# Attention scores as four 32-row matmul tiles into four banks at once

## Chip, cores and metric

The kernel runs on one core of a Trainium2 chip. The metric is the device time of one execution in microseconds (us), as the median of several runs. A profile is one further execution, recorded by the hardware profiler.

## What is computed

Eight sequences of 128 tokens by 512 features pass through two gated layers. Each layer adds an attention with the context and a feed-forward part, each scaled by the tanh of a gate. The first attention is an autocorrelation (Fourier tables, the nine strongest delays, a mix); the first feed-forward part is gated by blocks. The change concerns the second attention, which has 16 heads over latents of 32 features:

```python
def _L1_xattn_ref(Q, K, Wq_d, W_qk, Wkv_d, Wv_u):
    C_q = Q @ Wq_d
    C_kv = K @ Wkv_d
    CqWqk = (C_q @ W_qk).reshape(b, n, H, LKV)             # H = 16, LKV = 32
    scores = jnp.einsum('bnhl,bkl->bhnk', CqWqk, C_kv) / jnp.sqrt(LKV)
    attn = jax.nn.softmax(scores, axis=-1)
    V_up = (C_kv @ Wv_u).reshape(b, nkv, H, HD)
    out = jnp.einsum('bhnk,bkhd->bnhd', attn, V_up)
    return out.reshape(b, n, H * HD)
...
x = x + jnp.tanh(g_xattn[0]) * _L0_xattn_ref(_layernorm(x, axis=-1), ctx_4096, ctx_4096)
x = x + jnp.tanh(g_ffn[0]) * _L0_ffn_ref(_layernorm(x, axis=-1), L0_ffn_c1_w, L0_ffn_c2_w, L0_ffn_w1, L0_ffn_w2t)
x = x + jnp.tanh(g_xattn[1]) * _L1_xattn_ref(_layernorm(x, axis=-1), ctx_4096, L1_xattn_Wq_d, ...)
x = x + jnp.tanh(g_ffn[1]) * _L1_ffn_ref(_layernorm(x, axis=-1), L1_ffn_up, L1_ffn_down, L1_ffn_perm)
```

## The kernel before

The work is a pipeline written out by hand. Step t (0 to 9, the function `pipeline`) does the first attention of batch t (part a), the first feed-forward part of batch t-1 (part b) and the second attention of batch t-2 (part c). Steps 2 to 7 hold all three parts; step 8 holds b and c; step 9 holds c of the last batch and, as part d, the second feed-forward part of the first six batches, cut into 12 units (`head_up`, `head_down`, `gelu`). The units of the last two batches follow. Every engine has its own function `step`, a list of calls in a fixed order; each engine runs its list strictly in that order and waits on semaphores (`Signal`; `c_s.upto(s, n)` is "n increments of batch s"). So a wait in front of one instruction holds up everything behind it on that engine.

There are eight accumulation banks of 128 x 512 values. Banks 0 and 1 belong to part a, 4 to 7 to part b, 2 and 3 to part c. Part b works in four chunks: `hidden(q)` (L811) makes 512 columns, the vector engine masks them, `hidden_T(q)` (L822) turns them over, ScalarE copies the result as `hT_hi` (L524), VectorE makes the remainder `hT_lo` (L1239), and `ffn_out(q)` (L827) multiplies hi x hi, hi x lo and lo x hi, in 12 matmuls of 512 columns; only the last four need `hT_lo`.

Part c, the place of the change: `latents` (L848) makes the compressed queries and keys; `queries` (L862) fills `qT`, four groups of 4 heads x 32 features by 128 tokens. ScalarE writes the keys into `ckv` (L539), which is block-diagonal: 128 rows by 4 x 128 columns, zero outside the blocks (L1058). `scores(k)` (L869) is then one fp32 matmul per group k, 128 rows by 512 columns, which gives 4 heads in one bank; in the trace each shows as two records. Groups alternate between banks 2 and 3:

```python
if k >= 2:
    pe.wait_ge(*c_pT.upto(s, k - 1))
pe.matmul(bank[2 + k % 2][:], qT[:, k, :], ckv[:].rearrange("p r t -> p (r t)"), start=True, stop=True)\
```

For each group VectorE takes the maxima (`softmax_shift`, L1188), ScalarE the exponentials, one head at a time (`probs`, L552), TensorE turns the four 128 x 128 blocks over into the same bank (`probs_T`, L879), and ScalarE copies them out (`probs_T`, L563, 0.60 us each), which frees the bank (`c_pT`). `attended` (L883) multiplies by the values, in 16 matmuls with 32 output rows each, so on four tiles of 32 columns of the array.

TensorE's order in a full step, from `hidden(1)` on (L960 to L1003): `scores(0)`, `gate_2(2)`, `scores(1)`, `ffn_out(0)`, `hidden(2)`, `probs_T(0)`, `weights_T` of part a, `probs_T(1)`, `hidden_T(1)`, `gate_2(3)`, `scores(2)`, `scores(3)`, `ffn_out(1)`, `probs_T(2)`, `hidden_T(2)`, `probs_T(3)`, `weight_coefficients` of part a, `attended`. `weights_T` (L772) turns four blocks over into bank 0; `weight_coefficients` (L778) writes banks 1 and 0. ScalarE's order over the same stretch: `probs(0)`, `probs(1)`, `probs_T(0)`, `probs_T(1)`, `hidden_T(1)`, `probs(2)`, `probs(3)`, `weights_T`, `probs_T(2)`, `probs_T(3)`.

Of the kernel before, what the change touches and what calls it, by code (L numbers as in the profile page):

```python
# [11 lines left out]
ALU = mybir.AluOpType  # L12
ACT = mybir.ActivationFunctionType
AX = mybir.AxisListType.X

P = 128
NB = 8
# [7 lines left out]
LQ, LKV, NH, HD = 64, 32, 16, 32  # L25
RG = 4
HG = NH // RG
# [69 lines left out]
def build(nc, x, ctx_v, ctx_t, gates, c1r, c2r_in, w1_in, w2_in, wq_in, wqk_in, wkv_in, wv_in, up_in, down_in,  # L97
          perm, fwd_in, inv_in, ident_in, desc_in, out, scratch):
    es = ExitStack()
    with es:  # L100
        def sb(name, shape, dt=F32):
            return es.enter_context(nc.sbuf_tensor(name, shape, dt))

        s_const = es.enter_context(nc.semaphore("s_const"))

        def sig(name, per=1, base=0):
            return Signal(es.enter_context(nc.semaphore(name)), per, base, s_const)
# [53 lines left out]
        x2nT = x2n  # L161
        cq = sb("cq", [P, P])
        kv_s = sb("kv_s", [P, P], F32R)
        ckv = sb("ckv", [P, RG, P])
        qT = sb("qT", [P, CT, P])
        ctxT = qT
        va = sb("va", [P, D])
# [1 line left out]
        nsmax = sb("nsmax", [P, HG, RG])  # L169
        probs_all = sb("probs_all", [P, 2 + HG, D])  # L170
        pr = probs_all[:, 0:2, :].rearrange("p n (r t) -> p n r t", r=RG)
        prT = probs_all[:, 2:2 + HG, :]
        sums = sb("sums", [P, HG, RG])
# [7 lines left out]
        bank = [es.enter_context(nc.psum_tensor(f"bank{i}", [P, 512], F32)) for i in range(8)]  # L181
# [25 lines left out]
        a_xc = sig("a_xc")  # L207
        a_corrp = sig("a_corrp")
        a_corr = sig("a_corr")
# [15 lines left out]
        a_x1 = sig("a_x1")  # L225
# [33 lines left out]
        c_v = sig("c_v")  # L259
        c_qTp = sig("c_qTp")  # L260
        c_qT = sig("c_qT")
        c_s = sig("c_s", HG, 1)
        c_max = sig("c_max", HG)
        c_exp = sig("c_exp", HG)
        c_pTp = sig("c_pTp", HG)
        c_pT = sig("c_pT", HG)
# [31 lines left out]
        def hid(v, pair):  # L298

            if v % 2 == 0:  # L300
                return ffn[:, pair, :]
            if v < HALFWAY:
                return x_and_x1[:, pair, :]
            return (qT[:].rearrange("p c t -> p (c t)"), va[:])[pair]
# [12 lines left out]

        up_bank = lambda v, pair: bank[(0, 1, 4, 5)[2 * (v % 2) + pair]]
        down_bank = lambda v: bank[6 + v % 2]


        n2 = PIECE // D
# [153 lines left out]
        def _(act):  # L476
# [53 lines left out]
            def latents(s):  # L530
                act.wait_ge(*c_cqp.upto(s))
                act.wait_ge(*c_vp.upto(s - 1))
                for r in (0, 2):
                    e = act.activation(kv_s[LKV * r:LKV * (r + 1), :], bank[3][LQ:LQ + LKV, 0:P], ACT.Copy)
                e.then_inc(c_kvh.sem, 1)
                act.wait_ge(*c_s.upto(s - 1))
                for r in range(RG):
                    rows = slice(LKV * r, LKV * (r + 1))
                    e = act.activation(ckv[rows, r, :], bank[3][LQ:LQ + LKV, 0:P], ACT.Copy)  # L539
                e.then_inc(c_cq.sem, 1)  # L540
                act.activation(cq[0:LQ, :], bank[3][0:LQ, 0:P], ACT.Copy).then_inc(c_cq.sem, 1)

# [9 lines left out]
            def probs(k, s):  # L552
                act.wait_ge(*c_max.upto(s, k + 1))
                if k >= 2:
                    act.wait_ge(*c_pTp.upto(s, k - 1))
                else:
                    act.wait_ge(*c_x3Tp.upto(s - 1))
                for r in range(RG):
                    e = act.activation(pr[:, k % 2, r, :], bank[2 + k % 2][:, r * P:(r + 1) * P], ACT.Exp,  # L559
                                       bias=nsmax[:, k, r:r + 1], accum_out=sums[:, k, r:r + 1])  # L560
                e.then_inc(c_exp.sem, 1)

            def probs_T(k, s):  # L563
                act.wait_ge(*c_pTp.upto(s, k + 1))
                act.wait_ge(*c_st.upto(s - 1))
                act.activation(prT[:, k, :], bank[2 + k % 2][:], ACT.Copy).then_inc(c_pT.sem, 1)

            def attended(s):
                act.wait_ge(*c_pv.upto(s))
# [37 lines left out]
            def step(t, par, a, b, c):  # L607
# [16 lines left out]
                if c:  # L624
                    latents(sc)
# [52 lines left out]
                if c:  # L678
                    probs(2, sc)
                    probs(3, sc)  # L680
# [53 lines left out]
        def _(pe):  # L734
            def turn(dst, src, n, done):

                for k in range(n):
                    m = pe.transpose(dst[:, k * P:(k + 1) * P], src[:, k * P:(k + 1) * P], ident[:])  # L738
                m.then_inc(done.sem, 1)

            def first(s):

                return s == 0
# [28 lines left out]
            def weights_T(s):  # L772
                if first(s):
                    pe.wait_ge(s_ident.sem, 16)
                pe.wait_ge(*a_w.upto(s))
                turn(bank[0], e1.rearrange("p c t -> p (c t)"), CT, a_wTp)

            def weight_coefficients(s):  # L778
                pe.wait_ge(*a_wT.upto(s))
                for j in range(2):  # L780
                    pe.matmul(bank[1 - j][:], fwd[:, 2 + j, :], wT, start=True, stop=True).then_inc(a_wf.sem, 1)  # L781

# [83 lines left out]
                    m = pe.matmul(bank[3][:, k * P:(k + 1) * P], wqk[:, k * P:(k + 1) * P], cq[:], start=True, stop=True)  # L866
                m.then_inc(c_qTp.sem, 1)

            def scores(k, s):  # L869

                pe.wait_ge(*c_qT.upto(s))
                if k == 0:
                    pe.wait_ge(*c_v.upto(s))
                if k >= 2:
                    pe.wait_ge(*c_pT.upto(s, k - 1))
                pe.matmul(bank[2 + k % 2][:], qT[:, k, :], ckv[:].rearrange("p r t -> p (r t)"), start=True, stop=True)\  # L876
                    .then_inc(c_s.sem, 1)

            def probs_T(k, s):  # L879
                pe.wait_ge(*c_exp.upto(s, k + 1))  # L880
                turn(bank[2 + k % 2], pr[:, k % 2].rearrange("p r t -> p (r t)"), RG, c_pTp)

            def attended(s):  # L883

                pe.wait_ge(*c_pT.upto(s))
                for k in range(HG):
                    for r in range(RG):
                        h = RG * k + r
                        m = pe.matmul(bank[2][HD * r:HD * (r + 1), k * P:(k + 1) * P], va[:, HD * h:HD * (h + 1)],  # L889
                                      prT[:, k, r * P:(r + 1) * P], start=True, stop=True)  # L890
                m.then_inc(c_pv.sem, 1)

            def attended_T(s):
# [23 lines left out]

            def head_down(v):
                pe.wait_ge(*m_y.upto(v - 2))
                pe.wait_ge(*m_act.upto(v))  # L920
                for r in range(RG):
                    m = pe.matmul(down_bank(v)[HD * r:HD * (r + 1), 0:UT], down[:, RG * UNITS[v][1] + r, :],  # L922
                                  hid(v, r // 2)[:, r % 2 * UT:(r % 2 + 1) * UT], start=True, stop=True)
                m.then_inc(m_down.sem, 1)

            def step(t, par, a, b, c):
                sa, sb_, sc = t, t - 1, t - 2
# [40 lines left out]
                if d:  # L968
                    head_down(1)
                    head_up(3)  # L970
                if c:
                    scores(1, sc)
                if d:
                    head_up(4)
                if b:
# [8 lines left out]
                if b:  # L984
                    hidden_T(1, sb_)
                    gate_2(3, sb_)
                if c:
                    scores(2, sc)
                if d:
                    head_down(2)  # L990
                if c:
                    scores(3, sc)
                if b:
                    ffn_out(1, sb_)
                if c:
# [58 lines left out]
        def _(dve):  # L1054
            nc.vector.memset(neg_half[:], -0.5).then_inc(s_const, 1)
            nc.vector.memset(eps[:], EPS).then_inc(s_const, 1)
            nc.vector.memset(nine[:], NEG).then_inc(s_const, 1)
            nc.vector.memset(ckv[:], 0.0).then_inc(s_const, 1)  # L1058
            nc.vector.memset(cq[:], 0.0).then_inc(s_const, 1)
            for n, carried in enumerate((c_vp, c_s, c_attT, c_x3, c_x3Tp, c_x3T, c_st)):  # L1060
                nc.vector.memset(mx[:, 0, n:n + 1], 0.0).then_inc(carried.sem, carried.base)
            dve.wait_ge(s_const, 5)

            def stats(n, src, done, s):

# [121 lines left out]

            def softmax_shift(k, s):  # L1188

                dve.wait_ge(*c_s.upto(s, k + 1))  # L1190
                dve.tensor_reduce(nsmax[:, k, :], bank[2 + k % 2][:].rearrange("p (r t) -> p r t", t=P), AX, ALU.max,  # L1191
                                  negate=True).then_inc(c_max.sem, 1)

            def divided(s):
# [231 lines left out]
```

## Time and profile before

| | |
|---|---|
| runs | 469.12, 470.94, 471.27 us, median 470.94 |
| time of the profiled execution | 468.71 us |
| span from first to last instruction in it | 466.3 us |
| mean granted TensorE clock | 0.96 |
| busy | TensorE 406.7 us (87%), VectorE 336.1 (72%), ScalarE 226.6 (49%) |
| `scores` (L876) | 64 records, 32.6 us |

Times within the profile count from the first instruction of the span. An engine's busy time is the time in which it has an instruction in flight; TensorE's records overlap one another, since a matmul starts before the one ahead of it has left the array. So the pace of a run of matmuls is read from start to start, not from the length of a record.

### The profile page before, as it was taken

To read this page: it belongs to the slowest core of one execution; us is meant where nothing else is said; L and a number is where in the kernel's file an instruction comes from. 1 tells how busy PE (TensorE), PEld (TensorE's weight loads), DVE (VectorE), ACT (ScalarE), POOL (GpSimd) and SP (SyncE) were. 2 spreads that over 40 slices of the span, in tenths; PEclk is the share of its full clock that TensorE was granted. 3 is DMA by queue.
4 is the path that set the end of the run, shared out by engine and by line. 5 is a ranking of instruction groups with operands and counts; after the bars stand their busy time and mean duration, and the time that the engine had idled before them with its cause. 6 is when DMAs were issued, how large, how long until landed. Compare 5 with 4: busy or idle time off the path is not lost.

```text
span 466.3 us, 7062 instructions
## 1 busy us (share of the span) xinstructions
PE 406.7 (87%) x2424; PEld 293.7 (63%) x2424; DVE 336.1 (72%) x840; ACT 226.6 (49%) x618; POOL 81.4 (17%) x102
## 2 busy tenths in 40 slices
PE   4165969899999999999999999999999899696985
PEld 2133746677667766676667666866776677573763
DVE  3744997689778977897789778977997765632531
ACT  5522423455355525462646163717371445596852
POOL 1935069100020002000200020011001300100153
PEclk9668988999999999999999999999999999898998
DMA  8641146000110111010101010201011531100251
GB/s 293 194 138 45 46 135 174 4 1 14 56 45 1 27 44 45 2 42 27 45 1 59 11 45 2 67 2 46 0 25 62 187 158 46 46 1 1 79 167 70
DMA packets 19106, 28.62 MB, mean 61 GB/s; under 512 B 1664, under 2 KB 10880, under 8 KB 19072
## 3 DMA queue, kind: packets, MB, share of 16 engines
q1 hardware_dynamic: 8496, 16.98, 11.6%
q0 software_dynamic: 1552, 6.42, 4.0%
q10 hardware_dynamic: 9024, 4.79, 3.3%
q8 instruction: 19, 0.31, 0.3%
q14 instruction: 15, 0.12, 0.1%
HBM read 22.02 MB, written 6.29 MB: 61 GB/s over the span
## 4 chain that ended last, share of the span: by engine, by line
PE 72%; DVE 9%; ACT 9%; issue 5%; POOL 1%; ACTq 0%; DVEq 0%; POOLq 0%
PE bank L839 17%; PE bank L819 12%; PE bank L738 10%; PE bank L876 6%; PE bank L786 5%; PE bank L914 5%; PE bank L781 3%; PE bank L768 3%; PE bank L754 3%; PE bank L866 2%; PE bank L889 2%; DVE work L1110 2%; ACT work L488 2%; ACT work L490 2%; PE bank L922 1%
## 5 line engine op out<-in xcount | busy, mean ns | idle before, releaser
L412 POOL TENSOR_TENSOR vare<-mv,eps 128x1 f32<-128x1 f32 x32 | 6.5, 202 | 334.9 <-DVE mv L1068 334.9
L559 ACT ACTIVATE probs_all<-bank,nsmax 128x128 f32<-128x128 f32 x128 | 45.1, 378 | 35.4 <-DVE nsmax L1191 35.4
L524 ACT ACTIVATE hT_hi<-bank 128x512 fp32r<-128x512 f32 (+1 forms) x32 | 17.3, 541 | 84.2 <-PE bank L738 84.2
L839 PE MATMUL bank<-w_hi,hT_hi 128*128 128x512 f32 x112 | 41.4, 487 | 1.3 <-ACT hT_hi L524 1.1
L426 POOL TENSOR_TENSOR w_lo<-probs_all,w_hi 128x1024 fp32r<-128x1024 f32 x14 | 33.7, 2410 | 21.2 <-ACT w_hi L605 20.5
L819 PE MATMUL bank<-w_hi,x1T_hi 128*128 128x512 f32 (+1 forms) x128 | 33.8, 385 | 0.3 <-DVE x1T_lo L1232 0.3
L876 PE MATMUL bank<-ckv,qT 128*128 128x512 f32 x64 | 32.6, 609 | 0.1
L839 PE MATMUL bank<-w_hi,hT_lo 128*128 128x512 f32 x112 | 31.5, 398 | 1.3 <-DVE hT_lo L1239 1.3
L738 PE MATMUL bank<-ident,probs_all 128*128 128x128 f32 x192 | 29.4, 277 | 3.6 <-ACT probs_all L559 3.6
L1191 DVE TENSOR_REDUCE nsmax<-bank 128x4 f32<-128x512 f32 x32 | 21.5, 688 | 15.0 <-PE bank L876 14.8
L839 PE MATMUL bank<-w_lo,hT_hi 128*128 128x512 f32 x112 | 31.7, 400 | 0.0
L819 PE MATMUL bank<-w_hi,x1T_lo 128*128 128x512 f32 (+1 forms) x128 | 31.0, 364 | 0.0
L819 PE MATMUL bank<-w_lo,x1T_hi 128*128 128x512 f32 (+1 forms) x128 | 30.9, 363 | 0.0
L839 PEld LDWEIGHTS bank<-w_hi,hT_hi 128*128 128x128 f32 x112 | 20.8, 193 | 15.8 <-issue 11.6
L786 PE MATMUL bank<-work,inv 128*128 128x512 f32 x64 | 29.3, 600 | 0.0
L738 PEld LDWEIGHTS bank<-ident,probs_all 128*128 128x128 f32 x192 | 23.1, 142 | 8.7 <-ACT probs_all L559 5.1
L1123 DVE TENSOR_TENSOR work<-bank,work 128x512 f32<-128x512 f32 x32 | 20.0, 684 | 10.9 <-PE bank L781 10.9
L559 ACT ACTIVATION_READ_ACCUMULATOR probs_all<-bank,nsmax 128x1 f32 x128 | 27.7, 216 | 0.0
L738 PE MATMUL bank<-ident,ffn 128*128 128x128 f32 x144 | 23.1, 280 | 3.7 <-DVE ffn L1072 3.5
L839 PEld LDWEIGHTS bank<-w_hi,hT_lo 128*128 128x128 f32 x112 | 21.5, 193 | 6.5 <-DVE hT_lo L1239 1.7
L1239 DVE TENSOR_TENSOR hT_lo<-bank,hT_hi 128x512 fp32r<-128x512 f32 (+1 forms) x32 | 19.8, 619 | 7.9 <-ACT hT_hi L524 6.9
L819 PEld LDWEIGHTS bank<-w_hi,x1T_hi 128*128 128x128 f32 x128 | 21.1, 188 | 6.6 <-issue 3.3
(142 smaller groups left out, 951.7 us busy)
## 6 DMA issues: line engine op xcount, KB each, us to landing
probs_all<-in_w SPq DMA_DIRECT2D x14, 512.0 KB, 3.7
scratch<-probs_all ACTq DMA_DIRECT2D x16, 256.0 KB, 2.3
ctx_in<-in_ctx SPq DMA_DIRECT2D x8, 256.0 KB, 3.2
x_and_x<-in_x SPq DMA_DIRECT2D x8, 256.0 KB, 3.7
qT<-in_ctx_t SPq DMA_DIRECT2D x8, 256.0 KB, 2.7
probs_all<-in_c2r SPq DMA_DIRECT2D x2, 448.0 KB, 8.1
inv<-in_inv SPq DMA_DIRECT2D x1, 384.0 KB, 6.7
fwd<-in_fwd ACTq DMA_DIRECT2D x1, 256.0 KB, 3.4
```

The costliest lines, as they stand in the source:

```text
L426: i = pool.tensor_tensor(lo, raw, hi.bitcast(F32), ALU.subtract)
L524: act.activation(hT_hi[:, 0:n], bank[4][:, 0:n], ACT.Copy).then_inc(b_hT.sem, 1)
L559: e = act.activation(pr[:, k % 2, r, :], bank[2 + k % 2][:, r * P:(r + 1) * P], ACT.Exp, bias=nsmax[:, k, r:r + 1], accum_out=sums[:, k, r ...
L738: m = pe.transpose(dst[:, k * P:(k + 1) * P], src[:, k * P:(k + 1) * P], ident[:])
L786: m = pe.matmul(bank[1][:], inv[:, 2 + j, :], xo[:, j, :], start=j == 0, stop=j == 3)
L819: m = pe.matmul(bank[6][:, 0:n], x[:, k, :], w[:, k, k0:k0 + n], start=j == 0, stop=j == len(passes) - 1)
L839: m = pe.matmul(bank[7][:], x[:, k * P:(k + 1) * P], w[:, k0 // P + k, :], start=q == 0 and j == 0, stop=q == nq - 1 and j == len(passes) - 1)
L876: pe.matmul(bank[2 + k % 2][:], qT[:, k, :], ckv[:].rearrange("p r t -> p (r t)"), start=True, stop=True)\
L914: m = pe.matmul(up_bank(v, pair)[:, r * UT:(r + 1) * UT], w[:, g, 2 * pair + r, :], x[:, v, :], start=j == 0, stop=j == len(passes) - 1)
L1123: m = dve.tensor_tensor(xo[:, 2 * j + k, :], bank[1 - j][:], kf[:, 2 * j + k, :], ALU.mult)
L1191: dve.tensor_reduce(nsmax[:, k, :], bank[2 + k % 2][:].rearrange("p (r t) -> p r t", t=P), AX, ALU.max, negate=True).then_inc(c_max.sem, 1)
L1239: dve.tensor_tensor(hT_lo[:, 0:n], bank[4][:, 0:n], hT_hi[:, 0:n].bitcast(F32), ALU.subtract)\
```

## The change

`scores` becomes one block for all 16 heads. `ckv` is a plain 128 x 128 tile: the same 32 x 128 keys on each of the four groups of 32 rows. Each head is a matmul of its own over 32 rows by 128 columns (four groups k, in each the four row groups r), and row group r writes bank r, so that the four heads of a group go to four different banks. A bank now holds the four heads that share a row group; `softmax_shift`, `probs`, `probs_T` and `attended` index them in that way and keep their counts and shapes. Banks 0 and 1 belong to part a: the block waits until part a has read them (`a_xc`, `a_corr`), and `weights_T` and `weight_coefficients` of part a wait until the softmax has left bank 0 (`c_pT` 1) and bank 1 (`c_pT` 2). The last batch, whose step has banks 0 and 1 in use by part d, keeps banks 2 and 3, and takes two blocks of 8 heads. `scores(1)` to `scores(3)` go from the order of the other steps.

```diff
-        ckv = sb("ckv", [P, RG, P])
+        ckv = sb("ckv", [P, P])
...
-        c_s = sig("c_s", HG, 1)
+        c_s = sig("c_s", 1, 1)
...
+        score_bank = lambda r, s: bank[r] if s < NB - 1 else bank[2 + r % 2]
...
-                    e = act.activation(ckv[rows, r, :], bank[3][LQ:LQ + LKV, 0:P], ACT.Copy)
+                    e = act.activation(ckv[rows, :], bank[3][LQ:LQ + LKV, 0:P], ACT.Copy)
...
                 pe.wait_ge(*a_w.upto(s))
+                if s >= 2:
+                    pe.wait_ge(*c_pT.upto(s - 2, 1))
                 turn(bank[0], e1.rearrange("p c t -> p (c t)"), CT, a_wTp)
 
             def weight_coefficients(s):
                 pe.wait_ge(*a_wT.upto(s))
+                if s >= 2:
+                    pe.wait_ge(*c_pT.upto(s - 2, 2))
...
-            def scores(k, s):
+            def scores(turn_of, s):
...
                 pe.wait_ge(*c_qT.upto(s))
-                if k == 0:
-                    pe.wait_ge(*c_v.upto(s))
-                if k >= 2:
-                    pe.wait_ge(*c_pT.upto(s, k - 1))
-                pe.matmul(bank[2 + k % 2][:], qT[:, k, :], ckv[:].rearrange("p r t -> p (r t)"), start=True, stop=True)\
-                    .then_inc(c_s.sem, 1)
+                pe.wait_ge(*c_v.upto(s))
+                if turn_of:
+                    pe.wait_ge(*c_pT.upto(s, 2))
+                elif s + 2 < NB:
+                    pe.wait_ge(*a_xc.upto(s + 2))
+                    pe.wait_ge(*a_corr.upto(s + 2))
+                else:
+                    pe.wait_ge(*a_x1.upto(NB - 1))
+                for k in range(HG):
+                    for r in range(RG) if s < NB - 1 else (2 * turn_of, 2 * turn_of + 1):
+                        rows = slice(LKV * r, LKV * (r + 1))
+                        m = pe.matmul(score_bank(r, s)[:, k * P:(k + 1) * P], qT[rows, k, :], ckv[rows, :], start=True, stop=True)
+                m.then_inc(c_s.sem, 1)
...
-                if c:
-                    scores(1, sc)
...
-                if c:
-                    scores(2, sc)
-                if d:
+                if d:
+                    scores(1, sc)
                     head_down(2)
-                if c:
-                    scores(3, sc)
```

Below are three places of TensorE's order, of the kernel before and of the change. The names in brackets are the semaphores that the first instruction of a row waits for; L numbers differ between the two files. First, a full step from the end of `hidden(1)` to the start of `ffn_out(0)`, before (L876 is `scores`, L809 `gate_2`, L839 `ffn_out`):

```order
L819 MATMUL bank<-w_hi,x1T_lo 128x512 x4
L876 MATMUL bank<-ckv,qT 128x512 [waits c_v,c_qT]
L809 MATMUL bank<-c_s,r_s 128x512 [waits b_eq,b_r]
L876 MATMUL bank<-ckv,qT 128x512 [waits c_qT]
L839 MATMUL bank<-w_hi,hT_hi 128x512 [waits b_x2,b_hT]
```

The same place in the change (L890 is `scores`):

```order
L824 MATMUL bank<-w_hi,x1T_lo 128x512 x4
L890 MATMUL bank<-ckv,qT 128x128 [waits a_xc,a_corr,c_v,c_qT]
L890 MATMUL bank<-ckv,qT 128x128 x15
L814 MATMUL bank<-c_s,r_s 128x512 [waits b_eq,b_r]
L844 MATMUL bank<-w_hi,hT_hi 128x512 [waits b_x2,b_hT]
```

All 16 heads now stand in one block ahead of `gate_2(2)`, with two more semaphores to wait for. Next, the same step from `probs_T(0)` to the start of `ffn_out(1)`, before (`probs_all` is the softmax, `work` is `weights_T`, `ffn` is `hidden_T(1)`):

```order
L738 MATMUL bank<-ident,probs_all 128x128 [waits c_exp]
L738 MATMUL bank<-ident,probs_all 128x128 x3
L738 MATMUL bank<-ident,work 128x128 [waits a_w]
L738 MATMUL bank<-ident,work 128x128 x3
L738 MATMUL bank<-ident,probs_all 128x128 [waits c_exp]
L738 MATMUL bank<-ident,probs_all 128x128 x3
L738 MATMUL bank<-ident,ffn 128x128 [waits b_hTl,b_h]
L738 MATMUL bank<-ident,ffn 128x128 x3
L809 MATMUL bank<-c_s,r_s 128x256 [waits b_eq,b_r]
L876 MATMUL bank<-ckv,qT 128x512 [waits c_pT,c_qT] x2
L839 MATMUL bank<-w_hi,hT_hi 128x512 [waits b_hT]
```

The same place in the change:

```order
L739 MATMUL bank<-ident,probs_all 128x128 [waits c_exp]
L739 MATMUL bank<-ident,probs_all 128x128 x3
L739 MATMUL bank<-ident,work 128x128 [waits c_pT,a_w]
L739 MATMUL bank<-ident,work 128x128 x3
L739 MATMUL bank<-ident,probs_all 128x128 [waits c_exp]
L739 MATMUL bank<-ident,probs_all 128x128 x3
L739 MATMUL bank<-ident,ffn 128x128 [waits b_hTl,b_h]
L739 MATMUL bank<-ident,ffn 128x128 x3
L814 MATMUL bank<-c_s,r_s 128x256 [waits b_eq,b_r]
L844 MATMUL bank<-w_hi,hT_hi 128x512 [waits b_hT]
```

The two `scores` matmuls are gone, and `weights_T` has `c_pT` to wait for, which ScalarE gives when it has copied what `probs_T(0)` just turned over. Last, step 9 around the second half of the last batch, before:

```order
L738 MATMUL bank<-ident,probs_all 128x128 x3
L876 MATMUL bank<-ckv,qT 128x512 [waits c_pT,c_qT]
L922 MATMUL bank<-ffn,c 32x256 [waits m_act,m_y]
L922 MATMUL bank<-ffn,c 32x256 x3
L876 MATMUL bank<-ckv,qT 128x512 [waits c_pT,c_qT]
L738 MATMUL bank<-ident,probs_all 128x128 [waits c_exp]
```

The same place in the change:

```order
L739 MATMUL bank<-ident,probs_all 128x128 x3
L890 MATMUL bank<-ckv,qT 128x128 [waits c_pT,c_v,c_qT]
L890 MATMUL bank<-ckv,qT 128x128 x7
L936 MATMUL bank<-ffn,c 32x256 [waits m_act,m_y]
L936 MATMUL bank<-ffn,c 32x256 x3
L739 MATMUL bank<-ident,probs_all 128x128 [waits c_exp]
```

One block of 8 heads stands where two matmuls stood on either side of a `head_down`, and it waits for both earlier copies (`c_pT` 2). ScalarE's, POOL's and SP's orders are the same in both; VectorE's loses the one fill of `ckv` with zeros at the start.

## Rows read from the trace of the kernel before

**Rows 1.** Stretches: length, busy PE PEld DVE ACT POOL, clock, DMA share, GB/s
```profile
195.87:241.94 46.07, 44.55 (x265) 32.70 (x264) 38.35 (x101) 22.53 (x69) 3.21 (x8) 1.00 0.09 29
...
422.70:424.70 2.00, 2.00 (x8) 0.49 (x10) 0.00 (x0) 0.60 (x1) 0.00 (x0) 0.50 0.00 0
```
**Rows 2.** Groups by line and shape: busy us, mean ns | idle before
```profile
L876 PE MATMUL bank<-ckv,qT 128*128 128x512 f32 x64 | 32.6, 609 | 0.1
...
L889 PEld LDWEIGHTS bank<-probs_all,va 128*32 128x32 f32 x256 | 6.5, 109 | 6.4 <-issue 4.5 <-ACT probs_all L566 1.8
```
**Rows 3.** Timeline of TensorE, step 4: start, length, what [idle before]
```profile
195.87 1.02 PE L876 MATMUL bank<-ckv,qT 128*128 128x512 f32 x2
...
199.66 1.08 PE L839 MATMUL bank<-w_hi,hT_lo 128*128 128x512 f32 x4
...
203.32 0.60 PE L738 MATMUL bank<-ident,probs_all 128*128 128x128 f32 x4
203.76 0.60 PE L738 MATMUL bank<-ident,work 128*128 128x128 f32 x4
...
205.19 1.88 PE L876 MATMUL bank<-ckv,qT 128*128 128x512 f32 x4
206.50 1.48 PE L839 MATMUL bank<-w_hi,hT_hi 128*128 128x512 f32 x4
207.82 1.08 PE L839 MATMUL bank<-w_lo,hT_hi 128*128 128x512 f32 x4
208.74 1.08 PE L839 MATMUL bank<-w_hi,hT_lo 128*128 128x512 f32 x4
```
**Rows 4.** Timeline of TensorE, step 4, around the column-tiled block of `attended`
```profile
210.96 1.88 PE L781 MATMUL bank<-work,fwd 128*128 128x512 f32 x4
212.77 1.08 PE L889 MATMUL bank<-probs_all,va 128*32 128x128 f32 x32
213.78 0.74 PE L819 MATMUL bank<-w_hi,x1T_hi 128*128 128x256 f32 x4
214.36 0.63 PE L819 MATMUL bank<-w_lo,x1T_hi 128*128 128x256 f32 x4
214.83 0.63 PE L819 MATMUL bank<-w_hi,x1T_lo 128*128 128x256 f32 x4
```
**Rows 5.** Timeline of ScalarE, step 4
```profile
203.96 0.60 ACT L566 ACTIVATE probs_all<-bank 128x512 f32<-128x512 f32 x1 [0.51 <-PE bank L738]
204.83 0.60 ACT L566 ACTIVATE probs_all<-bank 128x512 f32<-128x512 f32 x1 [0.28 <-PE bank L738]
205.32 0.59 ACT L524 ACTIVATE hT_hi<-bank 128x512 fp32r<-128x512 f32 x1
```
**Rows 6.** Timeline of VectorE, step 4
```profile
198.63 0.68 DVE L1239 TENSOR_TENSOR hT_lo<-bank,hT_hi 128x512 fp32r<-128x512 f32 x1
```
**Rows 7.** Timeline of all engines, step 8
```profile
383.52 1.03 PE L738 MATMUL bank<-ident,probs_all 128*128 128x128 f32 x8
384.16 1.09 ACT L566 ACTIVATE probs_all<-bank 128x512 f32<-128x512 f32 x2 [3.40 <-PE bank L738]
...
385.13 0.60 ACT L524 ACTIVATE hT_hi<-bank 128x512 fp32r<-128x512 f32 x1
...
386.29 1.49 PE L839 MATMUL bank<-w_hi,hT_hi 128*128 128x512 f32 x4
```
**Rows 8.** Timeline of all engines, step 9
```profile
413.67 1.10 PE L876 MATMUL bank<-ckv,qT 128*128 128x512 f32 x2
414.69 0.64 PE L922 MATMUL bank<-x_and_x,c 128*32 128x256 f32 x8
...
422.77 1.92 PE L876 MATMUL bank<-ckv,qT 128*128 128x512 f32 x2
423.01 0.60 ACT L566 ACTIVATE probs_all<-bank 128x512 f32<-128x512 f32 x1 [0.72 <-PE bank L738]
...
428.88 0.66 PE L738 MATMUL bank<-ident,probs_all 128*128 128x128 f32 x4 [1.21 <-ACT probs_all L559]
```

More of the change, by code:

```diff
@@ L558, in probs @@
                 for r in range(RG):
-                    e = act.activation(pr[:, k % 2, r, :], bank[2 + k % 2][:, r * P:(r + 1) * P], ACT.Exp,
-                                       bias=nsmax[:, k, r:r + 1], accum_out=sums[:, k, r:r + 1])
+                    e = act.activation(pr[:, k % 2, r, :], score_bank(k, s)[:, r * P:(r + 1) * P], ACT.Exp,
+                                       bias=nsmax[:, r, k:k + 1], accum_out=sums[:, r, k:k + 1])
                 e.then_inc(c_exp.sem, 1)
@@ L565, in probs_T @@
                 act.wait_ge(*c_st.upto(s - 1))
-                act.activation(prT[:, k, :], bank[2 + k % 2][:], ACT.Copy).then_inc(c_pT.sem, 1)
+                act.activation(prT[:, k, :], score_bank(k, s)[:], ACT.Copy).then_inc(c_pT.sem, 1)
             def attended(s):
@@ L867, in queries @@
                 m.then_inc(c_qTp.sem, 1)
-            def scores(k, s):
+            def scores(turn_of, s):
                 pe.wait_ge(*c_qT.upto(s))
-                if k == 0:
-                    pe.wait_ge(*c_v.upto(s))
-                if k >= 2:
-                    pe.wait_ge(*c_pT.upto(s, k - 1))
-                pe.matmul(bank[2 + k % 2][:], qT[:, k, :], ckv[:].rearrange("p r t -> p (r t)"), start=True, stop=True)\
-                    .then_inc(c_s.sem, 1)
+                pe.wait_ge(*c_v.upto(s))
[11 more added lines that the diff above has]
+                m.then_inc(c_s.sem, 1)
             def probs_T(k, s):
                 pe.wait_ge(*c_exp.upto(s, k + 1))
-                turn(bank[2 + k % 2], pr[:, k % 2].rearrange("p r t -> p (r t)"), RG, c_pTp)
+                turn(score_bank(k, s), pr[:, k % 2].rearrange("p r t -> p (r t)"), RG, c_pTp)
             def attended(s):
@@ L889, in attended @@
                         m = pe.matmul(bank[2][HD * r:HD * (r + 1), k * P:(k + 1) * P], va[:, HD * h:HD * (h + 1)],
-                                      prT[:, k, r * P:(r + 1) * P], start=True, stop=True)
+                                      prT[:, r, k * P:(k + 1) * P], start=True, stop=True)
                 m.then_inc(c_pv.sem, 1)
@@ L1057, in _ @@
             nc.vector.memset(nine[:], NEG).then_inc(s_const, 1)
-            nc.vector.memset(ckv[:], 0.0).then_inc(s_const, 1)
             nc.vector.memset(cq[:], 0.0).then_inc(s_const, 1)
@@ L1061, in _ @@
                 nc.vector.memset(mx[:, 0, n:n + 1], 0.0).then_inc(carried.sem, carried.base)
-            dve.wait_ge(s_const, 5)
+            dve.wait_ge(s_const, 4)
             def stats(n, src, done, s):
@@ L1188, in softmax_shift @@
             def softmax_shift(k, s):
-                dve.wait_ge(*c_s.upto(s, k + 1))
-                dve.tensor_reduce(nsmax[:, k, :], bank[2 + k % 2][:].rearrange("p (r t) -> p r t", t=P), AX, ALU.max,
+                dve.wait_ge(*c_s.upto(s, 1 if s < NB - 1 else 1 + k // 2))
+                dve.tensor_reduce(nsmax[:, :, k], score_bank(k, s)[:].rearrange("p (r t) -> p r t", t=P), AX, ALU.max,
                                   negate=True).then_inc(c_max.sem, 1)
```

## Prediction

> **What bounds the kernel now.** I read the busy time by stretch first. In a full step, which lasts 46.07 us, TensorE has something in flight for 44.55, VectorE for 38.35, ScalarE for 22.53, at a granted clock of 1.00, which is 2.4 GHz [rows 1]. So in steps 2 to 7 TensorE's own work sets the pace, and what leaves its queue can shorten the step, as long as nothing it waits for turns up late. The second view is therefore the timeline around the softmax: TensorE, ScalarE and VectorE side by side [rows 3, 5, 6]. The reader is to see there how little room each result has before TensorE wants it: `hT_lo` is written by 199.31 and used from 199.66, 0.35 later [rows 3, 6]; `hT_hi` of chunk 1 is written by 205.91 [rows 5] and TensorE comes to it about a microsecond later. Steps 8 and 9 are read apart [rows 7, 8], since part a is missing there.
>
> **What the change takes away.** Two records of `scores` last 1.02 and four last 1.88 [rows 3], so one adds 0.43; a full step has 8, 3.44 us, half of them ahead of `ffn_out(0)` and half ahead of `ffn_out(1)`. All 64 together are 32.6 us of the busy time [rows 2].
>
> **What the block costs.** 16 heads of two records each, 128 columns instead of 512: 32 records of a quarter, 0.109 each (four transposes of that width come at a pace of 0.44 [rows 3]). If the four row groups work at once, that is 8 rounds, 0.87 us; if they go one by one, 32 x 0.109 = 3.49. No row of this trace has a tile of 32 rows. The nearest is `attended`, 32 records on four tiles of 32 columns [rows 4]. The four records ahead of it, at 0.43, end their stream at 210.96 + 1.72 = 212.68; the four behind it start at 213.78 and take 0.58 until the next four, which take 0.47, so TensorE is back at its pace at 213.89. The block costs 1.21: 0.87 of rounds and 0.34 for going into tiles and out again. The bounds: 0.87, if going in and out is free, and 3.49 + 0.34 = 3.83. I take 1.21, because that row differs from the new block in the direction of the tiles alone.
>
> Against this stands a rule of the Trainium skill (TensorE: Matmul & The Clock Gate, the section LDWEIGHTS (loading the stationary operand)): a weight load takes time by its columns, and 32 rows by 128 columns as long as 128 by 128. The 32 loads of `attended` are of 32 columns each, and their 6.5 us over eight batches [rows 2] make 0.81 a block. By the rule the new block loads four times as many columns; if those loads don't overlap, the sum is that of the first rival below, if they do, the one that I work out here, and no row shows which. The same page (Part 3, packing small matmuls) gives 3.07 times for four row tiles of 512 columns, which would make 3.44 / 3.07 = 1.12 as an estimate, and the sum 0.1 better.
>
> **What it adds, in a full step** (times of step 4). Up to `ffn_out(0)` TensorE gains 1.72 - 1.21 = 0.51. But `hT_lo` is VectorE's: it is written at 199.31 [rows 6] whatever TensorE does, as VectorE works without a gap there. With 0.04 for the wake-up (ScalarE starts at 203.96 after a turn that ended at 203.92 [rows 3, 5]) and 0.11 until the array is at its pace [rows 4], the last four matmuls of `ffn_out(0)` start at 199.46 instead of 199.66. Of 0.51 there remain 0.20, and `probs_T(0)` starts at 203.12 instead of 203.32.
>
> Now the first new wait. `weights_T` follows at once and wants bank 0, so ScalarE's copy of what `probs_T(0)` just turned over must be done: turn until 203.72, copy 203.76 to 204.36 [0.60, rows 5], `weights_T` at 204.41 instead of 203.56. A hole of 0.85; queued behind it are `probs_T(1)`, `hidden_T(1)` and `ffn_out(1)`. After 0.44 and a refill, `probs_T(1)` starts at 204.91 and ends at 205.51; ScalarE copies it from 205.55, and `hT_hi` behind it 0.49 later, as now (204.83 to 205.32 [rows 5]), until 206.63. `ffn_out(1)` can start at 206.68, and is at its pace at 206.78. TensorE would have been there at 204.91 + 0.44 + 0.44 + 0.13 (`gate_2(3)`, 256 columns) = 205.92: a second hole, 0.86. In the kernel before the `scores` of groups 2 and 3 filled this time, and `ffn_out(1)` ran from 206.90 (its second four start at 207.82, the third at 208.74, so four take 0.92 [rows 3]). So of the 2.23 that leave TensorE's queue, 0.31, 0.85 and 0.86 turn into waits (refills add some), and the step gains 0.12. Six full steps: **-0.7**.
>
> `weight_coefficients` waits for the copy of `probs_T(1)`, done near 206.1, four microseconds ahead: nothing. The block's waits for `a_xc` and `a_corr` end about two microseconds ahead of it: nothing. The zero fill of `ckv` lies in the start-up: nothing. SP's load of `ctxT`, released by `c_s`, is released earlier and needed 20 us later: nothing.
>
> **Step 8.** No `weights_T`, and no `hT_lo` that is late. `probs_T(0)` starts 0.51 earlier, at 383.01. ScalarE's first copy starts 0.64 after it and `hT_hi` 0.97 after that, as now (384.16, 385.13 [rows 7]): 383.65 and 384.62. With its 0.60 and the same 0.15 for wake-up and refill `ffn_out(1)` is at its pace at 385.37. Now it is at 386.29 + 0.40 = 386.69 (the 0.40 from step 4, 206.50 to 206.90). **-1.3**, and what follows (`probs_T(2)`, `attended`, the residual) moves along.
>
> **Step 9.** The first block has two row groups: 8 rounds again, 1.21, instead of 1.02 (413.67 to 414.69 [rows 8]): +0.2. The second block waits for the second copy (423.01 + 0.60, and 0.2 of delay: 423.85), where a matmul started at 422.77. The clock is at 0.50 there, 1.2 GHz, after TensorE has mostly waited [rows 1, 8]; 8 rounds of 0.22 put the end of the block near 425.9. Then come a maximum (0.7), two groups of exponentials (1.4 each, one behind the other) and `probs_T(3)` at about 429.5 instead of 428.88. The rest of the kernel hangs on it: **+0.6**.
>
> **Sum.** -0.7 - 1.3 + 0.6 = -1.4 us, 0.3%. The profiled execution took 468.71, 0.5% below the median of 470.94 of the runs shown; against it the sum gives 467.3, against the median 469.5. What is called no change here is within 0.5%, 2.35 us, about what a measurement of this kernel tells apart; the runs before lie 2.15 apart.
>
> **Rivals.**
> - *The row tiles load or stream one after another* (slower). The block costs 3.83, `probs_T(0)` comes 3.83 - 1.72 = 2.11 later, the two holes stay, and a full step loses 2.18: 13.1 for six. Step 8 gives -1.3 + 2.6 = +1.3, step 9, with 16 records in a row at half clock, some +2.7. **+17, 488.** For it: no row shows the overlap of 128-column weight loads. Against: tiles of 32 columns do overlap, weight loads too [rows 2, 4]. The point that decides: each microsecond of block beyond 1.21 costs six full steps, step 8 and about half of one in step 9, 7.5 in all, less what `hT_lo` takes anyway (the first 0.31 is free in the full steps). The time is as before with a block of 1.65, and 0.5% slower from 1.97. A rule by which this comes out is the one on LDWEIGHTS above.
> - *Two row groups overlap, or loads take half as long as feared.* Block 2.1: +3.3, **474.2**.
> - *The holes are filled* (faster). If the 2.23 a full step came through, with the same in step 8: 7 x 2.23 = 15.6, **455**. Against it: TensorE's order is fixed and the copy that `weights_T` waits for lasts 0.60 [rows 5]. A part of it, say half of one hole, gives another 2.5: **467**.
> - *The change does nothing* (16 matmuls treated as 4): that is the first rival, as each has weights of its own.
>
> **How the numbers follow.** Forecast (block between 0.9 and 1.9, holes as worked out, -2 to +2): 0.60. Slower: serial tiles 0.12, half overlap 0.12, a wait in step 9 or a third hole that I have not seen 0.04; together 0.28. Faster: smaller holes 0.12. The range reaches from half a hole less, with room for the runs' own scatter, 466, to the half overlap, 475; outside it are the serial case (0.12) and a small part of the faster one.
>
> **What would show it.** In the profile after: the block's 32 records between `hidden(1)` and `gate_2(2)` in about 1.2 us; in full steps an idle time of TensorE of some 0.8 ahead of `weights_T`, released by ScalarE's copy, and as much ahead of `ffn_out(1)`, released by `hT_hi`; a short one ahead of the `hT_lo` matmuls of `ffn_out(0)`; a full step of 45.9 us. The prediction is wrong in its price if the block takes over 1.7, and in its mechanism if `weights_T` starts without a wait or the step is shorter than 45.5.

## Result, and the profile after

The change takes 472.06 us (median of 20 runs, 470.01 to 475.58), the kernel before 469.55 in the same session (20 runs, 468.45 to 471.86): a ratio of 1.0055, 95% interval 1.0039 to 1.0072. It is slower by 2.5 us; the forecast was 1.4 us faster, to be called no change. The time lies inside the range of 466 to 475, but by luck: the range reaches so far up for row tiles that overlap only by half, which did not happen. Medians here and below are over all runs, while the ratios leave out, as slow, the few runs over 1.5% above a kernel's fastest. The profiled run took 472.89 with a span of 471.1.

The block itself came as forecast. TensorE's timeline of the change, step 4, answers to [rows 3]:

```profile
198.36 1.17 PE L890 MATMUL bank<-ckv,qT 32*128 32x128 f32 x32
199.46 0.50 PE L814 MATMUL bank<-c_s,r_s 128*128 128x512 f32 x1
...
201.76 1.21 PE L844 MATMUL bank<-w_hi,hT_lo 128*128 128x512 f32 x4
...
205.56 0.60 PE L739 MATMUL bank<-ident,probs_all 128*128 128x128 f32 x4
206.94 0.63 PE L739 MATMUL bank<-ident,work 128*128 128x128 f32 x4 [0.78 <-ACT probs_all L567]
207.40 0.60 PE L739 MATMUL bank<-ident,probs_all 128*128 128x128 f32 x4
...
209.18 1.21 PE L844 MATMUL bank<-w_hi,hT_hi 128*128 128x512 f32 x4 [0.62 <-ACT hT_hi L525]
210.22 1.08 PE L844 MATMUL bank<-w_lo,hT_hi 128*128 128x512 f32 x4
```

All 32 records are over in 1.10 us (198.36 to 199.46), where one after another they would take 3.49 at [rows 3]'s pace: the four row tiles work at once. Both holes are there with the releasers that were named: `weights_T` waits 0.78 for ScalarE's copy, `ffn_out(1)` 0.62 for `hT_hi`. Nearly all that the shorter scores give is taken back in the same step.

Step 8 has no `weights_T`, and there the gain stays. Its `ffn_out(1)`, to be compared with [rows 7], comes 17.92 us after the step's first `latents` record, where it came 18.86 after it before:

```profile
387.66 1.20 PE L844 MATMUL bank<-w_hi,hT_hi 128*128 128x512 f32 x4 [0.67 <-ACT hT_hi L525]
```

The loss is in step 9. The stretches of step 9 in the change, with columns as in [rows 1]: from the transposes of `x2n` to the first scores, from there to `attended`, from there to TensorE's last matmul, and all three:

```profile
404.62:415.50 10.88, 10.19 (x81) 8.69 (x81) 3.88 (x10) 7.56 (x18) 0.00 (x0) 0.72 0.02 4
415.50:432.78 17.28, 11.41 (x92) 8.33 (x88) 4.68 (x10) 12.20 (x44) 0.00 (x0) 0.76 0.01 1
432.78:465.57 32.79, 29.48 (x280) 22.46 (x280) 11.87 (x27) 18.98 (x36) 10.62 (x13) 0.92 0.31 105
404.62:465.57 60.95, 51.08 (x449) 39.47 (x449) 20.43 (x46) 38.74 (x97) 10.62 (x13) 0.84 0.17 58
```

And the same four stretches of the kernel before:

```profile
403.55:413.67 10.12, 9.36 (x82) 7.97 (x82) 3.75 (x9) 7.27 (x18) 0.00 (x0) 0.83 0.02 4
413.67:430.22 16.55, 12.23 (x65) 6.72 (x65) 4.99 (x10) 12.61 (x45) 0.00 (x0) 0.90 0.00 0
430.22:460.74 30.52, 27.22 (x280) 20.47 (x280) 11.87 (x27) 18.88 (x36) 10.64 (x13) 1.00 0.34 113
403.55:460.74 57.19, 48.81 (x425) 35.16 (x425) 20.61 (x46) 38.76 (x97) 10.64 (x13) 0.94 0.18 61
```

Each part is longer, and in each the clock column is lower: 0.84 against 0.94 over the whole. The last part is the plainest: the same 280 records on TensorE, 2.27 us more. The lower clock is not peculiar to this profile: over the whole kernel it is 0.937 to 0.951 in the 20 runs of the change, and 0.955 to 0.960 in 26 runs of the kernel before in the next session. TensorE's timeline of the change in step 9 answers to [rows 8]:

```profile
422.36 0.66 PE L739 MATMUL bank<-ident,probs_all 128*128 128x128 f32 x4 [2.07 <-ACT probs_all L560]
423.75 0.66 PE L739 MATMUL bank<-ident,probs_all 128*128 128x128 f32 x4 [0.74 <-ACT probs_all L560]
425.19 2.08 PE L890 MATMUL bank<-ckv,qT 32*128 32x128 f32 x16 [0.78 <-ACT probs_all L567]
427.19 1.08 PE L936 MATMUL bank<-ffn,c 128*32 128x256 f32 x8
429.58 1.11 PE L739 MATMUL bank<-ident,probs_all 128*128 128x128 f32 x4 [1.31 <-ACT probs_all L560]
430.98 1.12 PE L739 MATMUL bank<-ident,probs_all 128*128 128x128 f32 x4 [0.28 <-ACT probs_all L560]
432.78 1.92 PE L903 MATMUL bank<-probs_all,va 128*32 128x128 f32 x32 [0.69 <-ACT probs_all L567]
```

From the second block on TensorE is at half clock, 1.2 GHz: four transposes take 1.11 instead of 0.66, and `attended` takes 1.92, where [rows 4] have 1.08. Ahead of that it had waited three times with little between, 2.07, 0.74 and 0.78. The first of these waits is longer than in the kernel before, where the scores of group 1 stood shortly ahead of it; the change has them in the first block. The same place before:

```profile
420.46 0.66 PE L738 MATMUL bank<-ident,probs_all 128*128 128x128 f32 x4 [1.22 <-ACT probs_all L559]
```

### The profile page after: what moved, and what is told of

Read it like the earlier page. It is cut to its first block, busy times and chain, and to the rows that moved or that the text cites. A ratio compares the mean times of both kernels' runs of the same rounds, so it can differ in the third digit from the quotient of the medians.

```text
span 471.1 us, 7448 instructions
## 1 busy us (share of the span) xinstructions
PE 399.9 (85%) x2616; PEld 294.8 (63%) x2616; DVE 335.5 (71%) x839; ACT 226.2 (48%) x618; POOL 81.1 (17%) x102
## 4 chain that ended last, share of the span: by engine, by line
PE 70%; ACT 12%; DVE 10%; issue 6%; POOL 1%; DMA 1%; ACTq 0%; DVEq 0%; POOLq 0%
PE bank L844 18%; PE bank L824 12%; PE bank L739 10%; PE bank L791 5%; PE bank L928 5%; PE bank L769 3%; PE bank L786 3%; PE bank L755 3%; PE bank L890 2%; PE bank L903 2%; PE bank L871 2%; ACT work L489 2%; ACT work L491 2%; DVE work L1118 2%; PE bank L805 1%
## 5 line engine op out<-in xcount | busy, mean ns | idle before, releaser
L844 PE MATMUL bank<-w_hi,hT_hi 128*128 128x512 f32 x112 | 36.6, 443 | 5.6 <-ACT hT_hi L525 5.4
L1199 DVE TENSOR_REDUCE nsmax<-bank 128x4 f32<-128x512 f32 x32 | 20.5, 684 | 9.7 <-PE bank L890 9.7
L567 ACT ACTIVATE probs_all<-bank 128x512 f32<-128x512 f32 x32 | 19.1, 600 | 15.8 <-PE bank L739 15.8
```

The costliest lines, as they stand in the source:

```text
L567: act.activation(prT[:, k, :], score_bank(k, s)[:], ACT.Copy).then_inc(c_pT.sem, 1)
L844: m = pe.matmul(bank[7][:], x[:, k * P:(k + 1) * P], w[:, k0 // P + k, :], start=q == 0 and j == 0, stop=q == nq - 1 and j == len(passes) - 1)
L1199: dve.tensor_reduce(nsmax[:, :, k], score_bank(k, s)[:].rearrange("p (r t) -> p r t", t=P), AX, ALU.max, negate=True).then_inc(c_max.sem, 1)
```

## Experiments

**Step 9 with its old places.** First theory (A): the single wait of the second block for both copies is what costs; with four calls at the places of before, each one row group, it should go.

```diff
-                if turn_of:
-                    pe.wait_ge(*c_pT.upto(s, 2))
+                if turn_of >= 2:
+                    pe.wait_ge(*c_pT.upto(s, turn_of - 1))
...
-                    for r in range(RG) if s < NB - 1 else (2 * turn_of, 2 * turn_of + 1):
+                    for r in range(RG) if s < NB - 1 else (turn_of,):
```

> The changed kernel, but in step 9 the last batch's scores stand again as four calls at their four old places, one row group each into bank 2 or 3, with the old waits; steps 2 to 8 keep the block of four banks. Theory A (the loss sits in step 9, where one block waits for both copies, TensorE idles, and its clock falls to half for the rest of the softmax): steps 2 to 7 are even, step 8 gives 1.3 us, step 9 costs about 0.5 for going in and out of tiles four times, so the time is 0.9 us under the kernel before, ratio 0.998, and 3.4 us under the change. Rival B (the loss is in the start-up, which was 2.5 us longer in the profile of the change): as the change, ratio 1.005. Rival C (the holes ahead of weights_T and ffn_out(1) in the full steps are the loss): ratio 1.005 as well, with TensorE's hole of 0.8 in the profile unchanged.

Measured: 471.93, ratio 1.0037 (1.001 to 1.0065). The stretch from scores to `attended` fell to 15.75 us, so the wait went, but step 9 still takes 59.80 at 0.86. Splitting only the second block:

> The changed kernel, but in step 9 only the second block is split again: row group 2 waits for the first copy alone, row group 3 for the second, on either side of head_down(2); the first block of two row groups stays. If the wait for both copies is what costs (theory A): within 0.2% of the kernel with all four calls, ratio 0.998 to 1.000, and the half-clock stretch in step 9 is about 3.4 us long instead of 10. If the first block is what costs (it is in front of head_down(1) and head_up(3)): ratio 1.003 to 1.005.

Measured: 473.92, 1.0075 (1.0046 to 1.0105), step 9 64.26 at 0.79. Theory A falls: 1.5 us less up to `attended` did not bring the time back, which by A should have been 0.998. The split of the second block alone keeps the first wait, 2.07 ahead of `probs_T(0)`; the four calls have 0.80 there.

**The holes of the full step.** In steps with scores, `weights_T` goes behind `probs_T(1)`, `hidden_T(1)` and `gate_2(3)`.

```diff
-                if a:
+                if a and not c:
                     weights_T(sa)
...
                     gate_2(3, sb_)
+                if a and c:
+                    weights_T(sa)
```

> The changed kernel, but in steps 2 to 7 weights_T stands after probs_T(1), hidden_T(1) and gate_2(3) instead of between the two probs_T. If the holes are what the trace says (ScalarE's copy ahead of weights_T, and hT_hi behind it): the hole ahead of weights_T goes, ffn_out(1) starts 1.3 us earlier and then waits for hT_lo, which VectorE can't write sooner, so 0.5 us a full step, 2.9 in all: ratio to the kernel before about 0.9995, 0.6% under the change. Rival B (start-up) and theory A (step 9) leave the rest, some 2.5 us, as it is, so that the two parts add. If the holes cost nothing, since VectorE and ScalarE set the step anyway: ratio 1.005 as the change.

Measured: 469.59, 0.9981 (0.9958 to 1.0004). The hole ahead of `weights_T` is gone and a full step takes 45.60 us instead of 46.03. What is late next is VectorE's `hT_lo`; TensorE's timeline of step 4:

```profile
206.12 0.36 PE L814 MATMUL bank<-c_s,r_s 128*128 128x256 f32 x1
206.32 0.60 PE L739 MATMUL bank<-ident,work 128*128 128x128 f32 x4
206.99 1.20 PE L844 MATMUL bank<-w_hi,hT_hi 128*128 128x512 f32 x4
...
209.73 1.20 PE L844 MATMUL bank<-w_hi,hT_lo 128*128 128x512 f32 x4 [0.63 <-DVE hT_lo L1249]
```

With the four calls in step 9 as well:

> The last batch with four calls as before, and weights_T after gate_2(3): both edits together. Theory A and the holes: 0.9 + 2.9 = 3.8 us under the kernel before, ratio 0.992. Rival B: ratio 0.999.

Measured: 467.31, 0.9958 (0.993 to 0.9987), between the 0.992 of theory A and the 0.999 of rival B.

**The two halves of the change apart.** Steps 2 to 8 as the change with the last batch exactly as before, and the mirror of it. The row tiles read their keys from the diagonal blocks of the old `ckv`. The core of the first (the second is the same test the other way round):

```diff
+                if s == NB - 1:
+                    m = pe.matmul(score_bank(turn_of, s)[:], qT[:, turn_of, :], ckv[:].rearrange("p r t -> p (r t)"), start=True, stop=True)
-                for k in range(HG):
+                for k in range(HG if s < NB - 1 else 0):
```

> Steps 2 to 8 as the change; the last batch (step 9) exactly as before: four whole-array block-diagonal scores matmuls at their old places and with their old waits. Theory D (the loss is TensorE's half clock of step 9, 10 to 17 us long in every kernel that has 32-row tiles there, 3.4 us in the profile of before): the stretch from the attended block to the last matmul falls from 32.8 to about 30.5 us, the half-clock stretch after 420 us is about 3.4 us long, and ratio to before about 0.998 (full steps -0.1, step 8 -0.8). Theory E (the loss comes with steps 2 to 8, which shift the tail, or is drawn anew in each execution): the half-clock stretch stays 10 us or more and the ratio 1.003 to 1.005.

> The mirror: steps 2 to 8 as before (four whole-array scores matmuls, old waits), only the last batch in two blocks of 32-row tiles as in the change. Theory D: step 9 loses some 3 us by itself, ratio 1.006 to 1.007, half-clock stretch in step 9 of 10 us or more. Theory E: the loss is not in step 9, ratio about 1.000 to 1.002 and a half-clock stretch like that of before, 3.4 us.

> Steps 2 to 8 as the change, with weights_T issued after probs_T(1), hidden_T(1) and gate_2(3) in the steps that have scores; last batch exactly as before. Theory D: full steps 45.60 us, step 9 as before, so about -3.7 us: ratio 0.992, the fastest so far (0.9958 with the tiles in four calls in step 9). Theory E: like that one, 0.996.

> The kernel before, unchanged, for a second profile. If the start-up (to the first scores of step 2, 103.7 us in the first profile, 103.4 to 106.3 in the five others) is drawn anew in each execution, it lies anywhere in 103 to 107 here. Theory D: the half-clock stretch of step 9 is again short, about 3.4 us; theory E's second half (drawn anew): it may be 10 us or more here too.

Measured: full steps alone 472.31, ratio 1.0017 (0.9983 to 1.005), between the two theories. Last batch alone 474.29, 1.0076 (1.005 to 1.0102), near D's 1.006 to 1.007: the two blocks of step 9 lose by themselves at least about as much as the whole change (1.0055; the intervals overlap). Full steps with `weights_T` later, 465.80, 0.9916 (0.9885 to 0.9947), D's number, but not D's way: its step 9, to be as before, takes 59.69 us in the profile, whose execution, 467.44, is above the median. And D's picture of before was too good: its second profile has a longer stretch at half clock than 3.4 us, and takes 58.27 us for step 9 instead of 57.19:

```profile
413.68:428.85 15.17, 10.85 (x64) 6.14 (x65) 4.98 (x10) 12.61 (x45) 0.00 (x0) 0.98 0.00 1
428.85:461.83 32.98, 29.68 (x280) 22.56 (x280) 11.95 (x27) 18.89 (x36) 10.63 (x13) 0.90 0.31 105
403.56:461.83 58.27, 49.78 (x425) 36.60 (x425) 20.69 (x46) 38.76 (x97) 10.63 (x13) 0.91 0.18 60
```

So where the clock falls in step 9 differs between executions, and half clock has to be tested by taking it away.

**The waits filled.** TensorE gets matmuls that nobody reads, ahead of its waits in step 9, so many that they fill most of the longer waits; in the change, in before, and in the fastest kernel so far. The numbers below are those of the change.

```diff
+            def keep(s, n, free, b):
+                if s == NB - 1:
+                    pe.wait_ge(*free)
+                    for _ in range(n):
+                        pe.matmul(bank[b][:, 0:UT], wv_s[:, 0:P], wv_s[:, 0:UT], start=True, stop=True)
...
             def attention_T(s):
+                keep(s, 24, a_x1.upto(NB - 1), 0)
...
             def probs_T(k, s):
+                keep(s, (14, 5, 9, 1)[k], m_act.upto(3), 4)
```

> The change, with TensorE given extra work in the waits of step 9: 24 matmuls (128x256, of a weight with itself, into a free bank that nothing reads) ahead of attention_T, 4 ahead of latents, 14, 5, 9 and 1 ahead of the four probs_T, 5 each ahead of the second block, attended and attended_T; some 80% of each wait seen in the profile of the change. Theory F (the change loses because its longer waits of step 9 are followed by stretches at half clock, not because of its row tiles): the half-clock stretches between 400 and 460 us go from 20 us to 3.4 or none, and the time falls by about 5 us to 466, ratio 0.990 to 0.993. Rival G (the row tiles themselves hold the clock at half, or its fall has no cause in step 9): the second block and what follows stay at half clock, ratio 1.003 or more.

> The kernel before, with the same extra matmuls in the waits of its step 9 (24, 4; 9, 5, 3, 9 ahead of the four probs_T; 5 and 5). Theory F: half-clock stretches between 400 and 460 us go from some 7 to 10 us to 3.4 or none, ratio 0.993 to 0.997; and with the clock out of the way the change stands against before as the sum of the forecast had it, 1.4 to 2 us faster than this kernel. Rival G: no change of before (1.000), and the change still slower by 2 us.

> The row tiles in steps 2 to 8, weights_T later, the last batch as before (0.9916 so far), and the extra matmuls in step 9 as in the kernel above. Theory F: another 1.5 to 3 us, ratio 0.985 to 0.989. Rival G: 0.9916.

> The change, unchanged, for a second profile. If half clock in step 9 goes with the waits of the change (F), there are again some 17 to 24 us of it between 400 and 460 us, and the stretch from the scores of step 9 to the last matmul is again about 50 us (47.1 and 48.2 in the two profiles of before). The start-up is 40.4 to 42.6 us to the second batch's context matmul, by whether the clock falls once more at 11 us, in any kernel.

Measured: the change with its waits filled 467.12, ratio 0.9936 (0.9911 to 0.996); before with its waits filled 467.86, 0.9944 (0.9923 to 0.9964); the fastest 463.62, 0.9866 (0.9834 to 0.9898). Theory F holds in so far as the loss goes with the waits; that the change would then be 1.4 to 2 us faster than before did not come, it is 0.74. Rival G, that the tiles themselves hold the clock down, falls: the same two blocks run in step 9. The four stretches of step 9 in the change with its waits filled:

```profile
401.49:410.71 9.22, 8.68 (x85) 7.41 (x86) 3.76 (x9) 7.21 (x17) 0.00 (x0) 1.00 0.01 3
410.71:426.54 15.83, 13.98 (x127) 11.71 (x127) 4.79 (x10) 12.53 (x45) 0.00 (x0) 1.00 0.01 2
426.54:457.07 30.53, 27.95 (x285) 21.13 (x285) 11.86 (x27) 18.87 (x36) 10.62 (x13) 1.00 0.34 113
401.49:457.07 55.58, 50.61 (x497) 40.25 (x497) 20.41 (x46) 38.61 (x97) 10.62 (x13) 1.00 0.19 63
```

In before with its waits filled:

```profile
405.98:415.25 9.27, 8.69 (x86) 7.42 (x86) 3.75 (x9) 7.26 (x18) 0.00 (x0) 1.00 0.02 4
415.25:430.39 15.14, 14.42 (x95) 10.07 (x95) 4.98 (x10) 12.59 (x45) 0.00 (x0) 1.00 0.01 2
430.39:460.92 30.53, 27.95 (x285) 21.14 (x285) 11.86 (x27) 18.86 (x36) 10.62 (x13) 1.00 0.33 113
405.98:460.92 54.94, 51.06 (x465) 38.63 (x465) 20.60 (x46) 38.71 (x97) 10.62 (x13) 1.00 0.19 64
```

The clock reads 1.00 throughout in both. Now the reader can see what the tiles in step 9 cost without it: 15.83 against 15.14, 0.69 us, and nothing in the last part, 30.53 both. TensorE's timeline of the change with its waits filled shows the second block between two groups of the extra matmuls, at 1.16 instead of 2.08:

```profile
419.38 0.83 PE L750 MATMUL bank<-wv_s 128*128 128x256 f32 x5
420.31 1.16 PE L899 MATMUL bank<-ckv,qT 32*128 32x128 f32 x16
421.40 0.64 PE L947 MATMUL bank<-ffn,c 128*32 128x256 f32 x8
421.97 1.34 PE L750 MATMUL bank<-wv_s 128*128 128x256 f32 x9
```

The second profile of the change, unfilled, is the bad case again, 63.50 us for step 9. Rival B, the start-up, falls with it: the first `latents` record is at 91.61 us here, as in the kernel before (91.27 to 91.51 in its three profiles) and not at 93.92 as in the first profile of the change, and the span is as long, 471.2.

```profile
402.21:465.71 63.50, 53.66 (x449) 41.44 (x449) 20.48 (x46) 38.74 (x97) 10.63 (x13) 0.79 0.17 55
```

**Which part of step 9 goes with what.** Four more profiles.

> A second profile of the row tiles in steps 2 to 8 with the last batch as before. If the fall at the start of step 9 goes with the shortened step 8, the stretch from the transposes of x2n to the scores of step 9 is again 10.8 us at a clock of 0.73 (10.1 at 0.83 in both profiles of before); if it is drawn anew, 10.1 or 10.8.

> A second profile of the row tiles in steps 2 to 8 with weights_T later. If the fall at the start of step 9 goes with the shortened step 8, which this kernel has too, 10.8 us at 0.73; the first profile had 10.0 at 0.83, so that it is drawn anew or goes with the place of step 9 in time.

> A second profile of the change's last batch alone. Theory F: the start of step 9 as before (10.1 us at 0.83), and from its scores to the last matmul again some 51 to 52.6 us at a clock below 0.85 (47.1 and 48.2 in the profiles of before).

> A third profile of the kernel before: 10.1 us at 0.83 at the start of step 9 and 47 to 48.2 us from its scores to the last matmul, if the first two are typical; 50 us, if the loss is drawn anew in each execution of any kernel.

Step 9 in the profiles, us (mean clock of the whole of it):

| kernel | to the scores | to `attended` | to the last matmul | sum (clock) |
|---|---|---|---|---|
| before, three profiles | 10.12, 10.12, 10.12 | 16.55, 15.17, 15.16 | 30.52, 32.98, 32.99 | 57.19 (0.94), 58.27 (0.91), 58.27 (0.91) |
| change, two | 10.88, 10.76 | 17.28, 17.39 | 32.79, 35.35 | 60.95 (0.84), 63.50 (0.79) |
| change, `weights_T` later | 10.03 | 17.28 | 32.62 | 59.93 (0.86) |
| last batch alone, two | 10.13, 10.11 | 17.76, 17.74 | 34.84, 35.05 | 62.73 (0.81), 62.90 (0.81) |
| change, second block split | 11.04 | 17.90 | 35.32 | 64.26 (0.79) |
| change, last batch in four calls | 10.88 | 15.75 | 33.17 | 59.80 (0.86) |
| the same, `weights_T` later (`both`) | 11.24 | 17.13 | 32.99 | 61.36 (0.83) |
| full steps alone, two | 10.79, 10.84 | 17.09, 16.74 | 32.82, 30.52 | 60.70 (0.87), 58.10 (0.92) |
| full steps, `weights_T` later, two | 10.02, 10.04 | 16.80, 16.92 | 32.87, 32.74 | 59.69 (0.89), 59.70 (0.89) |

Each profile is one execution, and the sums of the kernels overlap. From the scores to the last matmul, the eight profiles with row tiles in the last batch, in whatever calls, take 48.92 to 53.22 us (51.3 in the mean), the seven with the last batch of before 47.07 to 49.91 (48.6). So the loss goes with the row tiles of the last batch, and not with the wait for both copies alone, which the second block split and the four calls do without. Whether it is the longer waits or the work that the shorter scores take out of the stretch is not shown: the extra matmuls make up for both. The first column is some 0.7 us longer where steps 2 to 8 have the tiles and `weights_T` has its place, and as before with `weights_T` later, but for `both` with 11.24. What makes the clock fall earlier at the start of step 9 stays open: TensorE waits equally long for `x2n` there, 3.26 in the change, 3.27 in before. So does why the full steps alone, whose last batch is that of before, need 16.7 to 17.1 us from the scores to `attended`, where two of the three profiles of before have 15.2.

## Why the prediction was wrong

**The step that failed is step 9, +0.6.** It followed the second block's wait up to `probs_T(3)` and then wrote that "the rest of the kernel hangs on it", so that what comes behind moves along at the clock of the profile of before. As a price of the blocks and their wait the 0.6 was near: at full clock they cost 15.83 - 15.14 = 0.69. But step 9 grew by 4.3 (mean of two profiles, 62.2, against 57.9 of three), and the other 3.7, which go when the waits are filled, are TensorE's half clock: some 0.7 at the start of the step, 1.0 from the scores to `attended`, and 1.9 behind, where nothing was changed. The longer wait ahead of `probs_T(0)`, 2.07 instead of 1.22, does not stand in the forecast at all. I had read the clock of 0.50 in [rows 1] and used it for the block's own rounds, as if the stretch were fixed in place; the forecast has no rival in which it grows, beyond "a wait in step 9 or a third hole that I have not seen" at 0.04.

The Trainium skill describes such a loss (TensorE: Matmul & The Clock Gate, the section HAM oscillation — how this bites in real kernels): waits between bursts of matmuls let TensorE's clock fall to the lower level, and the matmuls behind them pay. The runs agree: with the gaps filled by useless work, the change is 4.9 us faster (472.06 and 467.12, each from its own session) and the row of step 9 reads 1.00.

**The other steps:**
- *The block, 1.21 with the row tiles at once.* Right: 1.17 in the row, 1.10 to the next start. The rule of the Trainium skill on LDWEIGHTS (the same page, the section LDWEIGHTS (loading the stationary operand)) makes a weight load as long for 32 rows as for 128. The prediction weighed it as a serial block, which it is only if the loads don't overlap; here 32 loads with their matmuls are over in those 1.10.
- *The holes.* Both there, with the named releasers. Counted by starts, as the forecast does, they are 0.94 and 0.89 for 0.85 and 0.86; the 0.78 and 0.62 of the rows leave out the end of the record before. `probs_T(0)` gains 7.45 - 7.20 = 0.25 against its step's start (forecast 0.20), `ffn_out(1)` 11.95 - 11.86 = 0.09 at its second four (forecast 0.12). Of that 0.04 is left at the step's end (46.07 to 46.03). Six steps give 275.98 - 275.81 = 0.2, not 0.7: the sum multiplied a small rest of large terms by six.
- *Step 8, -1.3.* From its `latents` to the transposes of `x2n` it takes 34.88 instead of 36.12: -1.24. Right; some 0.7 of it is then lost at half clock at the start of step 9.
- *The sum.* -0.2 - 1.24 + 4.3 = +2.9 us of span, less 0.6 outside the span (1.79 in the profiled run of the change, 2.41 before): +2.3, measured +2.5. With the clock out of the way -0.2 - 1.24 + 0.64 = -0.8, and the two filled kernels stand 467.12 to 467.86, -0.74 (their intervals overlap, so the runs alone don't separate them from zero).
- *The rivals.* None of the slower ones was what happened; 472 lies between "no change" and half overlap, by another mechanism.

## What to carry to other kernels

Where TensorE sets the pace, time taken from its queue is worth only what the next results allow; ask for each shortened piece which copy on ScalarE or VectorE is late next, and move a turn that needs no late result into the hole, as `weights_T` later did (0.43 us a step). In a stretch where TensorE mostly waits, a change can cost more than what it adds (here 0.64 us of step 9 at full clock and 4.3 as it ran): read the granted clock of everything behind it, and put the risk of a longer stretch at half clock among the rivals, with the price from rows at both levels. Extra matmuls into a free bank can be a cheap cure: with them, the row tiles and `weights_T` later, the kernel takes 463.62, 1.3% less than before.

## What was not expected of the hardware

Filling step 9's waits made even the kernel before 0.56% faster, with 64 matmuls more on TensorE: half clock there had cost it 2.2 to 3.3 us all along (57.19 to 58.27 against 54.94). The start-up has a stretch of its own that differs between executions: the change reached its first latents at 93.92 us in one profile and at 91.61 in the other, the clock having fallen once more, at 11.3 us, in the first; so single profiles of one kernel can differ by 2.3 us ahead of any change. The Trainium skill (the same page, the section What's actually happening) says that the count of slow matmuls differs from run to run of one kernel; these two profiles agree.
